# GpSimd splits each half of a weight matrix into high and low parts in four pieces in place of one

## The chip, the cores and the metric

One core of one Trainium2 chip. The metric is the device time of one execution in microseconds (us), the median of several runs; lower is better.

## What is computed

A chain of four stages over 1250 nodes with 1024 numbers each, each stage with a layer norm ahead of it and a residual addition behind:

```python
x = x + relu(A_norm @ (layernorm(x) @ W) + b)            # GCN, 40000 edges
x = x + gates(layernorm(x))                              # one LSTM step with h = c = 0: gates i, c, o
h = relu(y @ W_self0 + mean(y) @ W_neigh0 + b0)          # y = layernorm(x); SAGE layer 1
x = x + (h @ W_self1 + mean(h) @ W_neigh1 + b1)          # SAGE layer 2
x = x + sum_e weight_e * (layernorm(x) @ expert_w[e] + expert_b[e])   # 8 experts, soft gate
```

Every matrix is 1024x1024 in float32. A product is made from high and low parts: a number is rounded to the format of the tensor engine (high), and what the rounding leaves is kept as a second number (low); high x high, high x low and low x high are added.

## The kernel before

The 1250 rows are ten tiles of 125. A weight matrix is worked in two halves of 512 columns; a half is a tile of 128 partitions x 4096 elements (8 chunks of the contraction x 512). There are 32 such halves, numbered n: 0 and 1 the GCN's, 2 to 7 the LSTM's three gates in two halves, 8 to 15 the two SAGE layers' (neighbours, self; two halves each), 16 to 31 the experts'. A pass of TensorE multiplies all ten tiles with one half: 240 matmuls of L1053.

**GpSimd** makes the parts. Two arenas in SBUF, n % 2, hold w_hi, w_lo and w_raw (w_lo and w_raw lie in the same place). `weights` (L464) waits until TensorE has ended pass n - 2 (semaphore pass_done), loads w_raw by a DMA from GpSimd's own queue (L469), waits for it, and calls `split` (L457): a cast of the whole half into w_hi (L459), a wait of GpSimd for that cast (semaphore w_hi_made, L460), a subtraction w_raw - w_hi into w_lo (L461), which raises w_ready. Halves 0 and 1 are loaded by the SP queue. Half 0 is split at L479; half 1 is split in two parts of 128x2048, written out by hand at L482 to L490, of which the first raises part_ready, so that TensorE can begin with it. SAGE's and the experts' halves are split in loops (`Fori`), with n made from the loop's variable.

**VectorE** has, beside it:
- in the histogram stage (about 26 to 222 us), for each of 160 groups of edges two one-hot tiles hot_k (L723), for every eighth group two tiles hot_p as well (L722), and an addition into counts (L732, from PSUM). TensorE multiplies the one-hots (L1043); in between, from the third tile on, it does the GCN's products. L782 on: the degrees.
- in the GCN's aggregation (about 250 to 393 us), a tile at a time: tmp (L857, from PSUM; L861, both inputs in SBUF), xo = max(tmp, 0) + xo (L864), and for the second half g_lo (L842, both inputs in SBUF). ScalarE waits for xo before it makes g_hi and then the next tile's adjacency a_hi (L570).
- norms: statistics L816 to L819, then xin or yn (L830, SBUF to SBUF). TensorE transposes that tile (L1064), ScalarE and VectorE make xt_hi and xt_lo (L876), and TensorE multiplies.
- the LSTM's gates: sum with the bias (L901, from PSUM), then tmp x cell (L927, L931), xo = tmp + xo (L934).
- SAGE: z_lo (L882), tmp (L953, L960), xo (L965 in layer 1, L968 in layer 2).
- experts: acc = ps * weight + acc (L996).

**The SP queue** loads the residual tile xo (L336), stores it (L340), loads the bias (L330) and the input tiles of the next norm, in an order written out by hand; there are two buffers xo, so the load for tile t + 2 waits for the store of tile t. TensorE's results go through a ring of five PSUM banks, freed by VectorE.

Of the kernel before, what the change touches and what calls it, by code (L numbers as in the profile page):

```python
# [5 lines left out]
F32 = mybir.dt.float32  # L6
# [4 lines left out]
ALU = mybir.AluOpType  # L11
# [7 lines left out]
KC = DIM // 128  # L19
# [10 lines left out]
SAGE_LAYERS = 2  # L30
THRESHOLD = 0.1
EXACT = 4096


RING = 5
# [28 lines left out]
def build(nc, x, src_c, dst_c, dst_g, gcn_w, gcn_b, lstm_w, lstm_b, sage_wn, sage_ws, sage_b,  # L64
# [6 lines left out]
    with ctx:  # L71
# [13 lines left out]
        def sem(name):  # L85
            return ctx.enter_context(nc.semaphore(name))
# [5 lines left out]
        def at(name, shape, dt, offset):  # L92
            t = nc.alloc_sbuf_tensor_at(name, shape, dt, offset=offset)
            n = 1
            for d in shape[1:]:
                n *= d
            used[name] = offset + n * mybir.dt.size(dt)
            return t
# [15 lines left out]
        w_hi = [at(f"w_hi{i}", [128, KC, HALF], F32R, W0 + i * 32768) for i in range(2)]  # L114
        w_lo = [at(f"w_lo{i}", [128, KC, HALF], F32R, W0 + i * 32768 + 16384) for i in range(2)]
        w_raw = [at(f"w_raw{i}", [128, KC, HALF], F32, W0 + i * 32768 + 16384) for i in range(2)]
# [118 lines left out]
        gcn_w_landed = [sem(f"gcn_w_landed{i}") for i in range(2)]  # L235
        w_turn = sem("w_turn")
        w_hi_made = sem("w_hi_made")
        part_hi_made = sem("part_hi_made")
        part_ready = sem("part_ready")
        w_ready = sem("w_ready")  # L240
        pass_done = sem("pass_done")
# [206 lines left out]
        @block.gpsimd  # L448
        def _(pool):
            nc.gpsimd.iota(iota[:], [[1, WCOLS]], base=0, channel_multiplier=0,  # L450
                           allow_small_or_imprecise_dtypes=True).then_inc(iota_done, 1)
            nc.gpsimd.iota(row_no[:], [[0, 1]], base=0, channel_multiplier=1,
                           allow_small_or_imprecise_dtypes=True).then_inc(iota_done, 1)
            nc.gpsimd.iota(steps_r[:], [[WIN, MAX_ROUNDS]], base=WIN, channel_multiplier=0,
                           allow_small_or_imprecise_dtypes=True).then_inc(iota_done, 1)

            def split(n, i):  # L457

                nc.gpsimd.tensor_copy(w_hi[i][:], w_raw[i][:]).then_inc(w_hi_made, 1)  # L459
                pool.wait_ge(w_hi_made, n + 1)  # L460
                nc.gpsimd.tensor_tensor(out=w_lo[i][:], in0=w_raw[i][:], in1=w_hi[i][:].bitcast(F32),  # L461
                                        op=ALU.subtract).then_inc(w_ready, 1)

            def weights(n, i, source, landed):  # L464


                pool.wait_ge(pass_done, n - 1)
                pool.sem_inc(w_turn, 1)
                pool.dma_start(w_raw[i][:], source).then_inc(w_landed[i], 16)  # L469
                pool.wait_ge(w_landed[i], landed)  # L470
                pool.sem_inc(w_turn, 1)
                split(n, i)

            def half(w, h):
                return w[:, bass.ds(h * HALF, HALF)].rearrange("(k p) n -> p k n", p=128)

            nc.gpsimd.memset(counts[:].bitcast(I32), 0).then_inc(zeroed, 1)
            pool.wait_ge(gcn_w_landed[0], 16)
            split(0, 0)  # L479

            pool.wait_ge(gcn_w_landed[1], 16)
            first, rest = slice(0, KC // 2), slice(KC // 2, KC)  # L482
            nc.gpsimd.tensor_copy(w_hi[1][:, first], w_raw[1][:, first]).then_inc(part_hi_made, 1)
            pool.wait_ge(part_hi_made, 1)
            nc.gpsimd.tensor_tensor(out=w_lo[1][:, first], in0=w_raw[1][:, first], in1=w_hi[1][:, first].bitcast(F32),
                                    op=ALU.subtract).then_inc(part_ready, 1)
            nc.gpsimd.tensor_copy(w_hi[1][:, rest], w_raw[1][:, rest]).then_inc(w_hi_made, 1)
            pool.wait_ge(w_hi_made, 2)
            nc.gpsimd.tensor_tensor(out=w_lo[1][:, rest], in0=w_raw[1][:, rest], in1=w_hi[1][:, rest].bitcast(F32),
                                    op=ALU.subtract).then_inc(w_ready, 1)  # L490

            pool.wait_ge(dmax_ready, 1)
            nc.gpsimd.partition_all_reduce(dmax_all[:], dmax[:], P, bass.bass_isa.ReduceOp.max).then_inc(dmax_done, 1)
            for n in range(N_LSTM, N_SAGE[0]):
                h, g = divmod(n - N_LSTM, 3)
                weights(n, n % 2, half(lstm_w[g], h), 16 * (n // 2))
            for layer in range(SAGE_LAYERS):
                with pool.Fori(0, HALVES) as h:
                    for i, w in enumerate((sage_wn[layer], sage_ws[layer])):
                        weights(N_SAGE[layer] + 2 * h + i, i, half(w, h), 16 * (N_SAGE[layer] // 2) + 16 * h)  # L500
            with pool.Fori(0, EXPERTS) as e:
                for h in range(HALVES):
                    source = expert_w[bass.ds(e, 1), :, h * HALF:(h + 1) * HALF].rearrange(
                        "e (k p) n -> p (e k) n", p=128)
                    weights(N_MOE + 2 * e + h, h, source, 16 * (N_MOE // 2) + 16 * e)
# [169 lines left out]
        def _(dve):  # L675
# [35 lines left out]
            def load_starts(first, n):  # L711
                _, values = nc.values_load_multi_w_load_instructions(
                    addr[0:1, bass.ds(first, n)], engines=[mybir.EngineType.DVE], min_val=0, max_val=NODES * TILES,
                    skip_runtime_bounds_check_because="VectorE clamps the offsets where it makes them")
                return values
# [77 lines left out]
            dve.wait_ge(dmax_done, 1)  # L793
            step(V.tensor_scalar(big_i[:], dmax_all[0:1, :], float(EXACT), None, ALU.is_gt))
            dve.sem_inc(big_ready, 1)
# [500 lines left out]
```

## Time and profile before

| what | us |
|---|---|
| median of 3 runs | 2540.44 (2537.97 to 2547.55) |
| span of the profiled execution | 2525.3 |
| TensorE busy in matmuls | 2274.4 (90%) |
| VectorE busy | 824.6 (33%) |
| ScalarE busy | 492.2 (19%) |
| GpSimd busy | 439.2 (17%) |

The profiled execution's own total is not listed beside its span; the median of the runs is 15.1 us above the span. Busy time on VectorE counts an instruction from its start to its end, with whatever it waits for in between. Places in the trace are given in us from the span's start. The page's chain of work that ended last goes for 68% of the span through TensorE, for 18% through DMAs and for 8% through VectorE.

### The profile page before, as it was taken

How to read it: one execution, taken by the hardware profiler on the slowest of the kernel's cores; microseconds unless marked ns; L12 is line 12 of the kernel's file. 1: busy time of each engine (PE TensorE's matmuls, PEld its weight loads, DVE VectorE, ACT ScalarE, POOL GpSimd, SP SyncE). 2: the span in 40 equal slices, each digit the busy share in tenths (PEclk: the TensorE clock that was granted, in tenths of full speed). 3: DMA queues.
4: the chain of work that ended last, by engine and by line, in shares of the span. 5: the costliest groups of instructions: out<-in, count | busy, mean ns of one | idle time of the engine just before them, and what ended most of it. 6: DMA issues, size and time to landing. Idle time of an engine off the chain costs nothing.

```text
span 2525.3 us, 24642 instructions
## 1 busy us (share of the span) xinstructions
PE 2274.4 (90%) x9830; PEld 1779.0 (70%) x9830; DVE 824.6 (33%) x1575; ACT 492.2 (19%) x829; POOL 439.2 (17%) x105
## 2 busy tenths in 40 slices
PE   1899775998994899989999998999999999999998
PEld 0577564776773777767877776866777777777777
DVE  6998535443343611122221215712111111111111
ACT  2896442310111221122221222200000000000000
POOL 4000102222220220210212200231222232222220
PEclk9999897999997899999999998998999999999999
DMA  3001322113112221212322223100001100000002
GB/s 92 27 33 69 97 91 102 61 53 99 42 58 92 87 80 50 76 48 96 112 74 82 69 67 127 43 34 0 34 33 45 55 33 33 33 33 33 33 33 81
DMA packets 52931, 154.27 MB, mean 61 GB/s; under 512 B 3340, under 2 KB 3797, under 8 KB 52713
## 3 DMA queue, kind: packets, MB, share of 16 engines
q1 hardware_dynamic: 36998, 90.09, 10.9%
q0 software_dynamic: 15840, 62.92, 7.2%
q8 instruction: 61, 1.00, 0.2%
q14 instruction: 32, 0.26, 0.0%
HBM read 124.27 MB, written 28.73 MB: 61 GB/s over the span
## 4 chain that ended last, share of the span: by engine, by line
PE 68%; DMA 18%; DVE 8%; ACT 2%; issue 2%; SPq 1%; DVEq 0%; ACTq 0%
PE ps L1053 58%; DMA x_d<-xo 7%; DMA a<-counts_d 5%; PE ps L1134 3%; PE ps L1136 2%; ACT a_hi L570 2%; PE ps L1064 2%; DMA xin<-x_d 2%; DVE hot_k L723 1%; PE ps L1249 1%; DVE counts L732 1%; DVE xo L934 1%; DMA bias<-lstm_b 1%; DVE xin L830 1%; PE ps L1166 1%
## 5 line engine op out<-in xcount | busy, mean ns | idle before, releaser
L1053 PE MATMUL ps<-w_hi,xt_hi 128*125 128x512 f32 x2560 | 1033.6, 404 | 49.5 <-DVE xt_lo L876 26.8
L1053 PE MATMUL ps<-w_lo,xt_hi 128*125 128x512 f32 x2560 | 1017.4, 397 | 0.0
L1053 PE MATMUL ps<-w_hi,xt_lo 128*125 128x512 f32 x2560 | 1015.7, 397 | 0.0
L1053 PEld LDWEIGHTS ps<-w_hi,xt_hi 128*125 128x125 f32 x2560 | 480.3, 188 | 174.5 <-issue 46.1
L1053 PEld LDWEIGHTS ps<-w_hi,xt_lo 128*125 128x125 f32 x2560 | 479.2, 187 | 121.7
L1053 PEld LDWEIGHTS ps<-w_lo,xt_hi 128*125 128x125 f32 x2560 | 479.8, 187 | 112.3
L996 DVE SCALAR_TENSOR_TENSOR acc<-ps,lg,acc 125x512 f32<-125x512 f32 x160 | 120.1, 751 | 743.4 <-PE ps L1053 742.8
L461 POOL TENSOR_TENSOR w_lo<-w_raw,w_hi 128x4096 fp32r<-128x4096 f32 x31 | 280.5, 9049 | 11.1 <-issue 8.5
L1134 PE MATMUL ps<-z_hi,a_hi 125*125 125x512 f32 x400 | 166.2, 415 | 37.1 <-ACT a_hi L570 35.4
L459 POOL CAST w_hi<-w_raw 128x4096 fp32r<-128x4096 f32 x31 | 111.9, 3609 | 313.7 <-DMA w_raw<-expert_w 137.5
L570 ACT ACTIVATE a_hi<-a 125x1250 fp32r<-125x1250 uint16 x40 | 102.6, 2565 | 326.7 <-DMA a<-counts_d 326.7
L1136 PE MATMUL ps<-z_lo,a_hi 125*125 125x512 f32 x360 | 147.9, 411 | 0.0
L469 POOL DMA_DIRECT2D w_raw<-expert_w x16 | 14.4, 900 | 686.8 <-PEq L1259 422.7
L1043 PE MATMUL ps<-hot_k,hot_p 125*125 125x250 bf16 x320 | 69.4, 303 | 70.6 <-DVE hot_k L723 34.9
L1134 PEld LDWEIGHTS ps<-z_hi,a_hi 125*125 125x125 f32 x400 | 77.8, 195 | 68.0 <-issue 28.0
L1043 PEld LDWEIGHTS ps<-hot_k,hot_p 125*125 125x125 bf16 x320 | 42.2, 150 | 103.1 <-issue 68.2
L1134 PE MATMUL ps<-g_hi,a_hi 125*125 125x512 f32 x200 | 82.0, 410 | 18.7 <-ACT a_hi L570 16.6
L517 ACT ACTIVATE dist<-iota,src_p 125x125 bf16<-125x125 bf16 x280 | 94.9, 390 | 17.7 <-DVEq L705 17.7
L723 DVE TENSOR_SCALAR hot_k<-iota,key 125x250 bf16<-125x250 bf16 x320 | 91.7, 324 | 0.2 <-issue 0.2
L960 DVE TENSOR_TENSOR tmp<-ps,tmp 125x512 f32<-125x512 f32 x40 | 27.7, 691 | 190.2 <-PE ps L1053 190.2
L953 DVE SCALAR_TENSOR_TENSOR tmp<-ps,deg_inv,bias 125x512 f32<-125x512 f32 x40 | 30.0, 751 | 174.2 <-PE ps L1144 174.2
L882 DVE TENSOR_TENSOR z_lo<-ps,z_hi 125x512 fp32r<-125x512 f32 x40 | 27.6, 691 | 168.6 <-ACT z_hi L602 168.6
(138 smaller groups left out, 1425.8 us busy)
## 6 DMA issues: line engine op xcount, KB each, us to landing
w_raw<-expert_w POOLq DMA_DIRECT2D x16, 2048.0 KB, 8.6
x_d<-xo SPq DMA_DIRECT2D x60, 250.0 KB
w_raw<-lstm_w POOLq DMA_DIRECT2D x6, 2048.0 KB, 11.2
a<-counts_d SPq DMA_DIRECT2D x40, 305.2 KB
xo<-x_d SPq DMA_DIRECT2D x40, 250.0 KB
xin<-x_d SPq DMA_DIRECT2D x18, 500.0 KB
w_raw<-sage_wn POOLq DMA_DIRECT2D x4, 2048.0 KB, 10.6
w_raw<-sage_ws POOLq DMA_DIRECT2D x4, 2048.0 KB, 11.6
```

The costliest lines, as they stand in the source:

```text
L459: nc.gpsimd.tensor_copy(w_hi[i][:], w_raw[i][:]).then_inc(w_hi_made, 1)
L461: nc.gpsimd.tensor_tensor(out=w_lo[i][:], in0=w_raw[i][:], in1=w_hi[i][:].bitcast(F32), op=ALU.subtract).then_inc(w_ready, 1)
L517: last = act.activation(dist[:, m % 3, c, :], iota[:, 0:P], ACT.Abs, scale=-1.0, bias=src_p[:, 2 * n + c:2 * n + c + 1])
L570: act.activation(a_hi[t % 2][:], source.rearrange("p (d b) -> p b d", b=TILES), ACT.Copy).then_inc(a_ready, 1)
L723: last = V.tensor_scalar(hot_k[:, slot, c, :], iota[:], key[:, col], None, ALU.is_equal)
L953: V.scalar_tensor_tensor(tmp[t % 2][:], bank(ja)[0:P, :], deg_inv[:, t:t + 1], bias[:], ALU.mult, ALU.add).then_inc(ps_free, 1)
L996: V.scalar_tensor_tensor(part, ps[b][0:P, :], lg[:, t, bass.ds(e, 1)], part, ALU.mult, ALU.add).then_inc(ps_free, 1)
L1043: last = mm(hist_ps[b][0:P, 0:WCOLS], hot_p[:, slot, c, 0:P], hot_k[:, slot, c, :], start=c == 0, stop=c == 1)
L1053: last = mm(dst[0:P, :], xt[:, t, k, :], w[i][:, k, :], start=k == 0 and n == 0, stop=k == KC - 1 and n == 2)
L1064: last = nc.tensor.transpose(dst[:, k * P:(k + 1) * P], y[:, c * 128:(c + 1) * 128], ident[:])
L1134: mm(dst[0:P, :], a_hi[t % 2][:, b, :], hi[:, b, :], start=b == 0, stop=False)
L1136: mm(dst[0:P, :], a_hi[t % 2][:, b, :], lo[:, b, :], start=False, stop=False)
```

## The change

`split` makes a half in four pieces of two chunks (128x1024): cast, wait, subtract, four times over. The semaphore w_hi_made is counted in pieces. w_ready is raised by the last subtraction. Half 1 goes through the same function, with part_ready raised by the second piece's subtraction; its own semaphore part_hi_made is gone.

```diff
+PIECES = 4
...
-        part_hi_made = sem("part_hi_made")
...
-            def split(n, i):
-
-                nc.gpsimd.tensor_copy(w_hi[i][:], w_raw[i][:]).then_inc(w_hi_made, 1)
-                pool.wait_ge(w_hi_made, n + 1)
-                nc.gpsimd.tensor_tensor(out=w_lo[i][:], in0=w_raw[i][:], in1=w_hi[i][:].bitcast(F32),
-                                        op=ALU.subtract).then_inc(w_ready, 1)
+            def split(n, i, halfway=False):
+
+                for c in range(PIECES):
+                    k = slice(c * KC // PIECES, (c + 1) * KC // PIECES)
+                    nc.gpsimd.tensor_copy(w_hi[i][:, k], w_raw[i][:, k]).then_inc(w_hi_made, 1)
+                    pool.wait_ge(w_hi_made, PIECES * n + c + 1)
+                    low = nc.gpsimd.tensor_tensor(out=w_lo[i][:, k], in0=w_raw[i][:, k], in1=w_hi[i][:, k].bitcast(F32),
+                                                  op=ALU.subtract)
+                    if halfway and c == PIECES // 2 - 1:
+                        low.then_inc(part_ready, 1)
+                low.then_inc(w_ready, 1)
...
             pool.wait_ge(gcn_w_landed[1], 16)
-            first, rest = slice(0, KC // 2), slice(KC // 2, KC)
-            nc.gpsimd.tensor_copy(w_hi[1][:, first], w_raw[1][:, first]).then_inc(part_hi_made, 1)
-            pool.wait_ge(part_hi_made, 1)
-            nc.gpsimd.tensor_tensor(out=w_lo[1][:, first], in0=w_raw[1][:, first], in1=w_hi[1][:, first].bitcast(F32),
-                                    op=ALU.subtract).then_inc(part_ready, 1)
-            nc.gpsimd.tensor_copy(w_hi[1][:, rest], w_raw[1][:, rest]).then_inc(w_hi_made, 1)
-            pool.wait_ge(w_hi_made, 2)
-            nc.gpsimd.tensor_tensor(out=w_lo[1][:, rest], in0=w_raw[1][:, rest], in1=w_hi[1][:, rest].bitcast(F32),
-                                    op=ALU.subtract).then_inc(w_ready, 1)
+            split(1, 1, halfway=True)
```

## Rows read from the trace of the kernel before

**Rows 1.** The page, part 1: busy us, share of the span, instructions of each engine.
```profile
PE 2274.4 (90%) x9830; PEld 1779.0 (70%) x9830; DVE 824.6 (33%) x1575; ACT 492.2 (19%) x829; POOL 439.2 (17%) x105
```

**Rows 2.** Groups of GpSimd's instructions: count, busy us, mean ns, idle before.
```profile
L461 POOL TENSOR_TENSOR w_lo<-w_raw,w_hi 128x4096 fp32r<-128x4096 f32 x31 | 280.5, 9049 | 11.1 <-issue 8.5
...
L489 POOL TENSOR_TENSOR w_lo<-w_raw,w_hi 128x2048 fp32r<-128x2048 f32 x1 | 4.6, 4554 | 0.1
```

**Rows 3.** Timeline, GpSimd and VectorE, 36 to 63 us: start, duration, instruction, [idle before].
```profile
36.23 3.60 POOL L459 CAST w_hi<-w_raw 128x4096 fp32r<-128x4096 f32 x1 [29.08 <-DMA w_raw<-gcn_w]
...
36.60 3.50 DVE L723 TENSOR_SCALAR hot_k<-iota,key 125x250 bf16<-125x250 bf16 x2
39.91 8.85 POOL L461 TENSOR_TENSOR w_lo<-w_raw,w_hi 128x4096 fp32r<-128x4096 f32 x1
...
40.34 8.47 DVE L722 TENSOR_SCALAR hot_p<-iota,src_p 125x125 bf16<-125x125 bf16 x1
48.71 1.88 POOL L483 CAST w_hi<-w_raw 128x2048 fp32r<-128x2048 f32 x1
48.73 1.95 DVE L723 TENSOR_SCALAR hot_k<-iota,key 125x250 bf16<-125x250 bf16 x1
...
62.19 0.47 DVE L723 TENSOR_SCALAR hot_k<-iota,key 125x250 bf16<-125x250 bf16 x2
...
62.91 0.47 DVE L723 TENSOR_SCALAR hot_k<-iota,key 125x250 bf16<-125x250 bf16 x2
```

**Rows 4.** The chain of waits in order of time: start, us, what.
```profile
275.70 8.35 DVE xo L864
...
429.76 8.42 DVE xin L830
...
547.73 3.57 DVE tmp L931
...
551.32 9.44 DVE xo L934
...
564.99 6.48 DMA x_d<-xo
...
608.93 8.50 DVE xo L934
...
736.88 9.42 DVE xo L934
...
842.66 8.21 DVE xin L830
...
1839.56 56.08 PE ps L1053 x240
```

**Rows 5.** Timeline of TensorE, where it stood idle in the LSTM's gates.
```profile
618.08 0.79 PE L1053 MATMUL ps<-w_hi,xt_hi 128*125 128x512 f32 x1 [9.79 <-DVE tmp L901]
635.21 0.50 PE L1053 MATMUL ps<-w_hi,xt_hi 128*125 128x512 f32 x1 [3.17 <-DVE cell L901]
```

**Rows 6.** Timeline of GpSimd, splits of the LSTM's halves.
```profile
274.58 8.91 POOL L461 TENSOR_TENSOR w_lo<-w_raw,w_hi 128x4096 fp32r<-128x4096 f32 x1 [8.52 <-issue]
...
425.11 3.60 POOL L459 CAST w_hi<-w_raw 128x4096 fp32r<-128x4096 f32 x1 [9.12 <-DMA w_raw<-lstm_w]
...
547.14 3.60 POOL L459 CAST w_hi<-w_raw 128x4096 fp32r<-128x4096 f32 x1 [10.95 <-DMA w_raw<-lstm_w]
```

**Rows 7.** Timeline of GpSimd in the experts' loop: a load's issue.
```profile
1896.45 0.90 POOL L469 DMA_DIRECT2D w_raw<-expert_w  x1 [35.26 <-PEq L1259]
```

**Rows 8.** The chain of waits in the SAGE layers.
```profile
1072.87 2.84 DVE xo L965
...
1267.57 3.90 DVE xo L968
...
1293.38 0.70 DVE xo L968
```

## The prediction

> **What bounds the kernel now.** I read the page first. TensorE is busy 90% of a span of 2525.3 us and GpSimd 17% [rows 1], so by shares alone GpSimd looks free. The groups of GpSimd give the price of a split: a subtraction of 128x4096 takes 9.05 us on the mean, one of 128x2048 4.55 us [rows 2]; the casts ahead of them take 3.60 and 1.88 us in the timeline, which I read next, GpSimd beside VectorE [rows 3]. Two VectorE one-hots of 125x250 take 0.47 us when undisturbed (62.19). While GpSimd casts or subtracts, the same instruction takes as long as GpSimd's: the pair of 36.60 takes 3.50 us and ends at 40.10, just past the cast's end at 39.83; the one-hot of 40.34 takes 8.47 us and ends at 48.81, just past the subtraction's end at 48.76. So VectorE stands still until one GpSimd instruction ends, and then gets in.
>
> The chain of waits says which of these stops cost time [rows 4]: xo at 275.70 (8.35 us), xin at 429.76 (8.42), xo at 551.32 (9.44), at 608.93 (8.50), at 736.88 (9.42), xin at 842.66 (8.21). Undisturbed, an xo takes 0.70 us (1293.38 [rows 8]). TensorE feels some of them: it stands idle 9.79 us at 618.08 and 3.17 at 635.21 [rows 5]. In the experts' loop, the last third of the span, the chain is TensorE alone, passes of 56.08 us end to end [rows 4], and nothing can be gained.
>
> **The change part by part.**
> Removed: 31 pairs of a cast and a subtraction of 128x4096 and two pairs of 128x2048. Added: 32 splits of four pairs of 128x1024. Length: from the two sizes of each [rows 2, 3] a cast costs 0.15 us plus 0.84 us per 1024 elements, so about 1.02 us, and a subtraction 0.05 to 0.2 plus 2.12 to 2.25, so about 2.36 us. A piece is 1.02 + 0.08 (the gap between cast and subtraction, 39.83 to 39.91 [rows 3]) + 2.36 = 3.46 us, four pieces 13.8 us where a split takes 12.7: some 1.1 us longer.
>
> Cover of that 1.1 us: after a load is landed and split, GpSimd waits again, 35 us in the experts' loop [rows 7], with the next matrix not needed before TensorE's pass ends. Behind a longer split on GpSimd's queue stand only that wait and the next load, which hang on TensorE. I cost it at nothing. If the cover were gone it would be at most 31 x 1.1 = 34 us. The semaphore part_hi_made vanishes and the four more waits per split are on GpSimd alone.
>
> **What moves** is when VectorE gets in: a stop ends after at most one piece's subtraction, 2.36 us, in place of up to 9.05. Stop by stop, on the chain:
> - Histogram, 36.2 to 61.7. At the handover from cast to subtraction two one-hots got through (36.60, x2), from subtraction to cast one (40.34 ends, 48.73 is stopped again for 1.95) [rows 3]. A group of edges needs two one-hots. In all, the one-hots of four groups get through in the stretch (counted over its VectorE rows, of which rows 3 show the first three and those behind the last stop). With pieces of 3.46 us one group goes through per piece: eight in some 28 us. Four or five groups more at VectorE's free pace of 0.72 us (62.19 to 62.91 [rows 3]) are 3 to 3.5 us, less 2 us by which the two splits end later: 1.5 us gained (0 to 3).
> - xo at 275.70. The subtraction began 8.52 us after its cast, at 274.58, with no releaser in the trace [rows 6]. The first piece's cast ends 2.58 us sooner (3.60 - 1.02), at 263.5; late by the same 8.52, its subtraction runs from 272.0 to 274.4 and the second one from 275.5 to 277.9. The xo of 275.70 is stopped to 277.9 and ends at 278.6 in place of 284.05. Each tile here has three operations with two inputs in SBUF, and the next ones meet pieces 3 and 4, so I take 5 us (3 to 7).
> - xin at 429.76. It comes 4.65 us after the cast at 425.11 [rows 6]. The second piece's subtraction starts 3.46 + 1.02 + 0.08 = 4.56 after it and ends at 6.9: xin then ends 0.6 us on, at 7.5. Now it ends at 438.18, 13.1 after the cast's start: 5.6 us gained. The twin at 842.66 gives 5.6 again, 11.2 together (8 to 15; the upper end if both slip in ahead of the second subtraction, the margin being 0.1 us).
> - xo at 551.32. Now its cast starts at 547.14 [rows 6]; the product tmp ahead of it waits for the cast, then xo for the whole subtraction, until 560.77. With pieces: the tmp of 547.73 gets in at 548.2, xo after the first subtraction at 551.2, and ends at 551.9. The second tile's two operations cost a stop each, so the store that went out at 564.99 goes out at about 557.8: 7.2 us earlier. The stores and loads of this gate follow each other at some 6.8 us a tile (6.48 and the issue [rows 4]), so the shift is kept. The xo at 608.93 then comes at about 602, ahead of the cast, but the load of the next matrix now collides with other tiles' stores and loads, and the last two tiles meet the pieces. TensorE can give back its idleness of 9.79 + 3.17 us [rows 5] and little more. I take 9.5 us for the two stops (6 to 14).
> - xo at 736.88: as 551.32, without a second stop: 7.2 us (5 to 9).
> - The two graph layers: xo of 1072.87 took 2.84, of 1267.57 3.90 [rows 8] in place of 0.70. The first was stopped by a cast and may meet the first subtraction instead: 0 to 2 us. The second, and a third like it in the last layer, lose up to 3.2 us now and up to 2.36 then, by their place in the pieces some 1 us: 2.2 us gained each at best. I take 3.5 (1 to 6).
> The sum is 1.5 + 5 + 11.2 + 9.5 + 7.2 + 3.5 = 37.9 us. The span is 2525.3; the median of the runs is 2540.44, 15.1 more, which I take for what lies around the span and leave as it is (the profiled execution's own total isn't listed). 2540.4 - 37.9 = 2502.5. The lower ends of the terms add to 23 us, the upper to 54: 2517 and 2486.
>
> A rule weighed: at 48.8, between a subtraction and the next cast with no semaphore between them, a one-hot did get through [rows 3]. I build on that row. The Trainium skill (GPSIMD Engine Reference, Instruction dispatch) says that a GpSimd core starts the next instruction as soon as it has finished its share of this one, other cores still writing; by that, the port need not come free there. By it the sum would be 37.9 - 9.5 = 28.4 us (rival B). The trace has the one place, and there the page does not hold for the port.
>
> **The rivals.**
> A. The gains are taken up again, because the chain of stores and loads (6.8 us a tile) or TensorE was nearly as late as VectorE, and later pieces stop the operations behind. For: three operations per tile need the way in the first aggregation, two in the last gate. Against: the idle gaps of TensorE [rows 5] are mostly explained by the stops. Half of the sum stays: 2540 - 19 = 2521.
> B. VectorE gets in only at cast to subtraction, where a semaphore separates them. A stop then lasts up to 2.36 + 1.02 = 3.4 us, and the histogram gains nothing: 8 stops on the chain (six of rows 4, two of rows 8) x 1.0 + 1.5 = 9.5 us less, 2512.
> C, slower. Nothing is handed over inside a split: GpSimd, with four times the instructions queued, keeps the way from the first cast to the last subtraction. A stop then ends with the split, 1.1 us later than now: 6 x 1.1 = 7 us for the stops of rows 4. The xo of 1072.87, which now waits for a cast only [rows 8], would wait for all four pieces, 10 us more. The histogram loses the groups that get through now, 3 us, and 2 us of length. 7 + 10 + 5 = 22 us: 2562. It decides if no VectorE instruction of the new trace gets in between two pieces, and turns the sign as soon as this holds for most of the splits. Against it: VectorE did get in at 39.83 and 48.76 [rows 3].
> D. The change does nothing, as GpSimd is off the path by its share of 17%: 2540. Against it: the six rows of the chain.
>
> **How the numbers follow.** The forecast's mechanism with most of the sum 0.66; A 0.14; B 0.10; C 0.05; D 0.05. A change under 0.5% (12.7 us) is about what a measurement can't tell from none. Faster takes the forecast, B and most of A: 0.89. Same: D and a little of A, 0.07. Slower: C less its small end, 0.04. The range takes in the terms' ends and, above, A's 2521: 2486 to 2522.
>
> **What would show it.** In the trace after: GpSimd with 256 or so instructions of 128x1024, near 1.02 and 2.36 us; no VectorE instruction of 0.7 us lasting over 3.2 us; the idle gaps of 8 to 10 us at TensorE shrunk to 2 to 4; the experts' passes at 56 us as before. I am wrong if the stops still last 8 us (C), if TensorE waits on w_lo, or if the last gate's chain of stores starts no earlier.

## The result and the profile after

The first measurement gave 2486.02 us (2480.29 to 2488.85, 4 runs) against 2543.99 us before (2537.97 to 2548.66, 4 runs), a ratio of 0.9768 (95% interval 0.9745 to 0.9791). Five more rounds (r5 below) gave 2485.37 against 2531.32 us, 0.9818 (0.9798 to 0.9839). The changed kernel came out the same both times; the kernel before did not. Its 42 executions beside the experiments lie between 2524.2 and 2550.8 us, with a median of 2536.0, and the four of the first set all lie above that median. The two measurements leave a gain of 46 to 58 us. Set against the median of the 42, the nine executions of the changed kernel (median 2485.4) give 50.6 us, and I take some 46 to 51. Those nine lie within 9 us of each other (2480.3 to 2488.9), the 42 within 27.

The page of the profile after: part 1, and the two groups of GpSimd.

```profile
PE 2268.7 (91%) x9830; PEld 1773.5 (71%) x9830; DVE 779.5 (31%) x1575; ACT 492.2 (20%) x829; POOL 481.3 (19%) x295
...
L463 POOL TENSOR_TENSOR w_lo<-w_raw,w_hi 128x1024 fp32r<-128x1024 f32 x128 | 310.2, 2423 | 19.1 <-issue 8.8
L461 POOL CAST w_hi<-w_raw 128x1024 fp32r<-128x1024 f32 x128 | 142.3, 1112 | 321.4 <-DMA w_raw<-expert_w 139.3
```

The span is 2482.8 us where it was 2525.3. Against [rows 1], GpSimd is busy 42 us longer (439.2 to 481.3) and VectorE 45 us less, with the same 1575 instructions: what went is time in which its instructions stood waiting.

The timeline of GpSimd and VectorE in the histogram stage, where [rows 3] had 3.50 and 8.47 us:

```profile
37.63 1.04 POOL L461 CAST w_hi<-w_raw 128x1024 fp32r<-128x1024 f32 x1 [30.48 <-DMA w_raw<-gcn_w]
38.76 2.39 POOL L463 TENSOR_TENSOR w_lo<-w_raw,w_hi 128x1024 fp32r<-128x1024 f32 x1
...
38.00 0.95 DVE L720 TENSOR_SCALAR hot_k<-iota,key 125x250 bf16<-125x250 bf16 x2
39.20 2.02 DVE L719 TENSOR_SCALAR hot_p<-iota,src_p 125x125 bf16<-125x125 bf16 x1
41.12 1.10 DVE L720 TENSOR_SCALAR hot_k<-iota,key 125x250 bf16<-125x250 bf16 x1
...
49.35 3.15 DVE L720 TENSOR_SCALAR hot_k<-iota,key 125x250 bf16<-125x250 bf16 x2
52.76 3.15 DVE L720 TENSOR_SCALAR hot_k<-iota,key 125x250 bf16<-125x250 bf16 x2
```

The reader sees one pair of one-hots per piece, starts 3.41 us apart (49.35, 52.76): the first of the pair waits for the subtraction, the second for the cast.

The chain of waits in order of time, which answers to [rows 4] and [rows 8]:

```profile
430.89 0.79 DVE xin L827
...
470.36 56.06 PE ps L1050 x240
...
544.73 2.58 DVE tmp L928
547.33 1.42 DVE xo L931
548.77 5.84 DMA x_d<-xo
...
604.16 1.07 DVE xo L931
...
641.79 56.06 PE ps L1050 x240
...
716.54 2.59 DVE tmp L928
719.16 1.42 DVE xo L931
720.59 5.62 DMA x_d<-xo
...
813.07 2.81 DVE xin L827
...
967.11 56.06 PE ps L1050 x240
...
1034.89 2.40 DVE xo L962
```

No stop of VectorE on the chain of this trace is longer than 2.81 us (2.86 in r5's); they were 8.2 to 9.4. TensorE's idle 9.79 us of [rows 5] is gone, and of the 3.17 us 2.14 are left:

```profile
613.37 0.50 PE L1050 MATMUL ps<-w_hi,xt_hi 128*125 128x512 f32 x1 [2.14 <-DVE cell L898]
```

**Stage by stage.** The marks are the starts of the first aggregation product, of the first transposition of an xin, and of the first full pass of the LSTM (478.57 in the trace before), of its second half (663.66), of SAGE's second half (1005.14) and of the experts' second half (1632.44). Each number is the mean of two profiled executions, before and r1, after and r5.

| stretch | before | after | gained | forecast |
|---|---|---|---|---|
| start to aggregation (histogram) | 249.9 | 248.7 | 1.2 | 1.5 |
| aggregation, to the first xin | 159.8 | 158.1 | 1.7 | 5 |
| first norm and pass | 71.0 | 63.4 | 7.6 | 5.6 |
| LSTM, three passes | 185.4 | 171.1 | 14.2 | 9.5 |
| last gate, second norm, half of SAGE 1 | 342.0 | 327.5 | 14.5 | 12.8 |
| rest of SAGE, first experts | 628.8 | 622.3 | 6.5 | 3.5 |
| experts to the end | 891.0 | 891.9 | -0.9 | 0 |
| span | 2527.9 | 2483.1 | 44.9 | 37.9 |

Two traces a side are few: in one stretch the two of the same kernel differ by up to 4.3 us (the fifth, after and r5). Traces of other runs below (r4, r7, r8, r9) have a stretch's own halves either whole or in four pieces. With them there are four a side, and the second to the sixth stretch gain 2.7, 8.1, 13.7, 14.8 and 4.7 us: the sixth, SAGE, is the one that shrinks.

### The profile page after: what moved, and what is told of

The parts are those of the page before. It is cut to its first block, busy times and chain, and to the rows that moved or that the text cites. A ratio compares the mean times of both kernels' runs of the same rounds, so it can differ in the third digit from the quotient of the medians.

```text
span 2482.8 us, 24892 instructions
## 1 busy us (share of the span) xinstructions
PE 2268.7 (91%) x9830; PEld 1773.5 (71%) x9830; DVE 779.5 (31%) x1575; ACT 492.2 (20%) x829; POOL 481.3 (19%) x295
## 4 chain that ended last, share of the span: by engine, by line
PE 68%; DMA 19%; DVE 6%; issue 2%; ACT 2%; SPq 1%; DVEq 0%; ACTq 0%
PE ps L1050 59%; DMA x_d<-xo 9%; DMA a<-counts_d 5%; PE ps L1131 3%; PE ps L1133 2%; ACT a_hi L567 2%; DMA xin<-x_d 2%; PE ps L1061 1%; DVE hot_k L720 1%; PE ps L1246 1%; DVE counts L729 1%; DMA bias<-lstm_b 1%; DMA xin<-h_d 1%; PE ps L1040 1%; PE ps L1163 1%
## 5 line engine op out<-in xcount | busy, mean ns | idle before, releaser
L463 POOL TENSOR_TENSOR w_lo<-w_raw,w_hi 128x1024 fp32r<-128x1024 f32 x128 | 310.2, 2423 | 19.1 <-issue 8.8
L461 POOL CAST w_hi<-w_raw 128x1024 fp32r<-128x1024 f32 x128 | 142.3, 1112 | 321.4 <-DMA w_raw<-expert_w 139.3
L1131 PEld LDWEIGHTS ps<-z_hi,a_hi 125*125 125x125 f32 x400 | 76.9, 192 | 63.4 <-issue 26.2
L1133 PEld LDWEIGHTS ps<-z_lo,a_hi 125*125 125x125 f32 x360 | 69.7, 193 | 16.5
```

The lines of the kernel that those rows point to most:

```text
L461: nc.gpsimd.tensor_copy(w_hi[i][:, k], w_raw[i][:, k]).then_inc(w_hi_made, 1)
L463: low = nc.gpsimd.tensor_tensor(out=w_lo[i][:, k], in0=w_raw[i][:, k], in1=w_hi[i][:, k].bitcast(F32), op=ALU.subtract)
L1131: mm(dst[0:P, :], a_hi[t % 2][:, b, :], hi[:, b, :], start=b == 0, stop=False)
L1133: mm(dst[0:P, :], a_hi[t % 2][:, b, :], lo[:, b, :], start=False, stop=False)
```

## The experiments

All times stand beside runs of the kernel before on the same chip.

**r1, the kernel before again.** No edit.

> The kernel before, unchanged. In the two profiles the change took 42.5 us off the span, in the medians 58 us; the profiled execution of the kernel after lies 1.7 us under its own time, that of before 15 us under the median. Theory 1 (stops of VectorE, and executions that differ): a span of before is normally about 2540 us, 1 to 2 us under its time, the profile of before was of a quick execution, and some of its stops fall in other places from one execution to the next. So spans here between 2525 and 2548 and a new profile in which the stops sum to more. Theory 2 (a cost outside the span, such as loading code): spans stay at 2525 and the time lies 15 us above each.

2532.64 us (2525.19 to 2542.66, 10 runs), ratio 0.9992 (0.9972 to 1.0013). Every run here lists its span: the time is 1.6 to 1.7 us longer than it, in all 10 runs and in the 42 of the kernel before. Theory 2 falls. The profile repeats the stops to within 1.5 us (429.76: 8.42, here 433.79: 8.49). Both profiled executions (spans of 2525.3 and 2530.5 us) are shorter than most, so no trace shows what the stops are in a long one. The granted clock does go with the time: over these 52 runs it lies between 0.953 and 0.962 of full speed, lower in the longer ones (correlation -0.83). Which of the two causes the other, and what differs from one execution to the next, stays open.

**r2, r3: two and eight pieces.**

```diff
-PIECES = 4
+PIECES = 2        # r2; 8 in r3
```

> Two pieces per split (128x2048). Theory 1: a stop lasts up to 4.55 us, so the gain is between none and that of four pieces: 20 to 40 us under before, 2505 to 2525 us. If nothing is handed over between a subtraction and the next cast (rival B), a stop lasts up to 6.5 us and the gain is 10 to 20 us. If the gain came from anything but the length of one GpSimd instruction (a threshold), it would be all 58 us or nothing.

2500.43 us (2497.72 to 2506.15), ratio 0.9867 (0.9838 to 0.9896). The gain of 36 us is one of the 20 to 40 expected. The time is 5 us below the expected range, which was reckoned from a slower kernel before than the 2536.0 us measured beside it.

> Eight pieces per split (128x512), each about 0.6 us cast and 1.3 us subtraction; a split about 16.5 us. Theory 1: stops of at most 1.3 us, but the histogram stage's two splits are some 5 us longer: 2475 to 2488 us, a little under the change. Rival (the number of handovers costs more than their length): slower than the change by 5 to 20 us.

2469.60 us (2467.93 to 2470.35), ratio 0.9741 (0.9716 to 0.9766): faster than the change, and below the range that I gave. With one, two, four and eight pieces the ratio is 1, 0.987, 0.982 and 0.974: time falls with the length of one GpSimd instruction at each step, with no threshold. In the eight-piece trace the three LSTM passes take 169.04 us and the chain there is TensorE's alone. A view of the busy time in that stretch shows something that the stops did to TensorE beside its idle time. These are the kernel before, the change and eight pieces, each in its own stretch of three passes:

```profile
478.57:663.66 185.09, 171.22 (x721) 134.98 (x721) 67.62 (x61) 25.29 (x40) 41.07 (x9) 0.97 0.21 66
```
```profile
470.36:641.79 171.43, 168.38 (x720) 133.15 (x721) 56.41 (x61) 25.30 (x40) 48.02 (x27) 1.00 0.22 72
```
```profile
463.86:632.90 169.04, 168.13 (x720) 133.24 (x721) 44.96 (x61) 25.31 (x40) 52.41 (x51) 1.00 0.22 73
```

The columns are the stretch, its length, busy us of PE, PEld, DVE, ACT and POOL with their counts, granted clock, DMA share and GB/s. The granted clock was 0.97 before and 1.00 after: part of the stretch before ran at the lower of the two levels, and its 720 matmuls are busy 2.8 us longer. That part is the 11 us from 613 to 624 us, with a mean granted clock of 0.53; TensorE had stood idle 9.79 us up to 618.08. The 2.8 us are not a cost in time of their own: the chain of waits there goes through DMAs and VectorE until the bias has landed, and from the first operation that uses it to the end of the stretch both traces take 29.2 us:

```profile
627.38 7.06 DMA bias<-lstm_b
634.46 0.70 DVE cell L901
```
```profile
605.55 7.05 DMA bias<-lstm_b
612.62 0.70 DVE cell L898
```

The first pair is from the trace before, where the stretch ends at 663.66, the second from that of the change, where it ends at 641.79.

**r4, r12: only halves 0 and 1 in pieces** (four and eight), the others whole. The lines below are r4's; r12 has `PIECES = (8, 1, 1, 1)` in the form of r7's edit.

```diff
-                for c in range(PIECES):
+                pieces, made = (PIECES, PIECES * n) if isinstance(n, int) and n < 2 else (1, n + 2 * PIECES - 2)
+                for c in range(pieces):
...
```

> Pieces only for halves 0 and 1 (histogram stage), all others whole as before. Theory 1, by the two profiles: the histogram stage gives 1 to 2 us, so 2538 to 2546 us, no difference that can be measured. Rival: the part of the 58 us that the profiles do not show lies here, and the time falls by 15 us.

2531.94 us (2517.97 to 2542.29, 10 runs), ratio 0.9984 (0.9960 to 1.0009): no difference that can be told, as forecast; the rival's 15 us are not there.

> Eight pieces for halves 0 and 1 alone, all others whole as before. By the traces eight pieces start the aggregation 6.9 us earlier than before: 5 to 8 us faster than before. If the GCN's stage waits the lead away on its chain of stores and loads, less.

2530.44 us (2518.47 to 2538.13, 10 runs), ratio 0.9976 (0.9950 to 1.0001), on the edge of what can be told. In the traces the aggregation starts at 243.2 us in r12, where it started at 249.9 before and at 247.7 in r4, so the histogram's lead of 6.6 us is there. How much of it reaches the end can't be told from these runs.

**r5, the change again.** No edit.

> The changed kernel again, against the kernel before in five rounds. The executions of the kernel before spread over 24 us (2525 to 2549, median 2536 of 19), and its first four were drawn from the upper part. Theory 1 (the change is worth what the two traces show, 42 us, plus some us of clock lost in the stops that varies): ratio 0.978 to 0.984, a median of about 2486 against 2536, and a narrower spread than before's, under 15 us. Rival (the first 58 us are its worth): ratio 0.977 or under.

2485.37 us (2483.09 to 2488.05), ratio 0.9818 (0.9798 to 0.9839), inside what theory 1 expected. The rival, that the first 58 us are its worth, falls. The five executions lie within 5 us of each other, a narrower spread than before's, as expected.

**r6, the cast whole and only the subtraction in four.**

```diff
-                for c in range(PIECES):
-                    k = slice(c * KC // PIECES, (c + 1) * KC // PIECES)
-                    nc.gpsimd.tensor_copy(w_hi[i][:, k], w_raw[i][:, k]).then_inc(w_hi_made, 1)
-                    pool.wait_ge(w_hi_made, PIECES * n + c + 1)
+                nc.gpsimd.tensor_copy(w_hi[i][:], w_raw[i][:]).then_inc(w_hi_made, 1)
+                pool.wait_ge(w_hi_made, n + (1 if isinstance(n, int) and n == 0 else 2))
+                for c in range(PIECES):
+                    k = slice(c * KC // PIECES, (c + 1) * KC // PIECES)
                     low = nc.gpsimd.tensor_tensor(...)
...
```

Half 1, whose lines are not shown, keeps its two casts of 128x2048, with two subtractions behind each.

> The cast of a half stays whole, only the subtraction is made in four pieces, one behind the other with no semaphore between them. Theory 1 (VectorE gets in at the end of any GpSimd instruction): most of the gain, as the stops by subtractions shrink to 2.4 us and only those by casts stay at 3.6: 2486 to 2500 us. Rival B (it gets in only where GpSimd waits for a semaphore): the four subtractions act as one, 2530 to 2545 us, and the trace shows stops of 8 to 9 us as before.

2496.60 us (2492.31 to 2500.47), ratio 0.9866 (0.9841 to 0.9891). Its timeline, GpSimd and VectorE in the aggregation:

```profile
273.94 10.73 POOL L474 TENSOR_TENSOR w_lo<-w_raw,w_hi 128x1024 fp32r<-128x1024 f32 x4 [7.72 <-issue]
275.64 1.24 DVE L870 SCALAR_TENSOR_TENSOR xo<-tmp,xo 125x512 f32<-125x512 f32 x1 [3.04 <-DMA xo<-x_in]
...
277.67 1.99 DVE L848 SCALAR_TENSOR_TENSOR g_lo<-z_raw,dinv,g_hi 125x512 fp32r<-125x512 f32 x1 [0.79 <-ACT g_hi L592]
...
280.36 2.08 DVE L867 SCALAR_TENSOR_TENSOR tmp<-z_raw,dinv,tmp 125x512 f32<-125x512 f32 x1
282.47 2.75 DVE L870 SCALAR_TENSOR_TENSOR xo<-tmp,xo 125x512 f32<-125x512 f32 x1
```

Four subtractions stand in one merged row (273.94 to 284.67), with no semaphore between them, and three operations of VectorE with two inputs in SBUF end inside it, at 276.88, 279.66 and 282.44; the fourth ends just behind it. Rival B is refuted: VectorE gets in between two GpSimd instructions that no semaphore separates. What is lost against the change, about 11 us, goes with the whole casts (a tmp at 539.13 waits 3.64 us, one at 717.07 3.78): between the traces the LSTM's three passes have 6.5 us of it (177.6 us for 171.1).

**r7, r8, r9: where the gain lies.** The split takes its number of pieces by stage: halves 0 and 1, LSTM, SAGE, experts.

```diff
-PIECES = 4
+PIECES = (4, 4, 4, 1)     # r7; (2, 4, 1, 1) in r8, (2, 1, 4, 1) in r9
...
-                split(n, i)
+                split(n, i, PIECES[stage], PIECES[stage] * n + BEFORE[stage] - PIECES[stage] * STARTS[stage])
```

> Four pieces for halves 0 to 15, the sixteen halves of the experts whole. Theory 1: in the experts VectorE never needs GpSimd's way except for the norm of the first fused pass (yn, 7.53 us at 1589 in the trace before), which was hidden: 2482 to 2490 us, as the change. Rival (the shorter stops in the experts' stage carry part of it): 5 us or more slower than the change.

2485.10 us (2481.82 to 2490.15), ratio 0.9822 (0.9796 to 0.9848): the sixteen halves of the experts give nothing, as forecast.

> Four pieces only for the LSTM's halves 2 to 7 (those that meet the GCN's aggregation and the gates); halves 0 and 1 in two pieces each, the rest whole. Half 8, which stops the last gate at 736.88, is not among them. By the traces up to the pass that begins at 663.66, halves 2 to 7 give 8 + 14 = 22 us: 2508 to 2518 us.

2503.88 us (2501.27 to 2509.33), ratio 0.9894 (0.9868 to 0.9921): 27 us, and 4 us below the expected range. More than the 22 that the traces up to 663.66 gave, which its own trace does not explain by a stop (the stop of 9.44 us is at 718.10, as before). That trace has 21 us in the stretches where its halves are in pieces (157.9, 63.7 and 173.5 us), none in the fifth (342.0), and 4 in SAGE (624.7 for 628.8), where nothing was changed: TensorE is busy 580.7 us there, in the two traces before 585.7 and 587.0.

> Four pieces only for halves 8 to 15, which stop the last gate (736.88), the next norm (842.66) and the SAGE layers; halves 0 and 1 in two pieces each, the rest whole. Theory 1 (each stop counts by itself): the stages after the pass that begins at 663.66 gave 15 + 6 = 21 us between the traces, and together with the 27 us of halves 2 to 7 alone this makes the whole 46: 2508 to 2516 us where before stands at 2531 to 2536. Rival (the gains overlap, one stage's lead is waited away in the next): together with halves 2 to 7 they make clearly more or less than 46.

2517.73 us (2507.14 to 2523.97), ratio 0.9918 (0.9883 to 0.9953): 20 us, the time 2 us above the expected range. The two parts make 27 + 20 = 47 us and the whole made 46. The intervals of the parts allow some 11 us either way, so the sum alone proves little; the stretches say more. In r9's trace the second to the fourth are as long as before (160.6, 70.7 and 185.3 us), the fifth and sixth as short as in the change (326.6 and 621.7). A stretch gains by the halves split in it, whatever the others do: the stops count one by one, and a lead gained in one stage is kept in the next.

**r10, r11: further along the same line.** Eight pieces for halves 0 to 15; in r11 halves 0 and 1 in sixteen pieces of 128x256.

```diff
-PIECES = 4
+PIECES = (8, 8, 8, 1)     # r10; (16, 8, 8, 1) in r11
...
+                    cols = slice(0, HALF) if pieces <= KC else slice(c % 2 * HALF // 2, (c % 2 + 1) * HALF // 2)
```

> Eight pieces for halves 0 to 15, the experts' halves whole. Theory 1: as eight pieces everywhere, 2466 to 2472 us; the experts' splits stop nothing that counts. Rival: 5 us more or less.

2473.19 us (2461.95 to 2475.62), ratio 0.9753 (0.9718 to 0.9788), the same as eight pieces everywhere as far as these runs can tell (1 us above the expected range).

> As the last one, but halves 0 and 1 in sixteen pieces of 128x256. In the histogram stage eight pieces put the first product of TensorE at 78.6 us in place of 84 to 85: VectorE's one-hots get through about every 1.9 us. With sixteen a piece lasts about 1.1 us and a group of one-hots still goes through at each, so VectorE nears its free pace, but the two splits last some 36 us. Theory 1: 0 to 3 us faster than eight pieces, 2464 to 2470 us. Rival (GpSimd's own length begins to count, the products wait for w_lo): 3 us or more slower, with TensorE waiting on GpSimd.

2476.36 us (2467.13 to 2481.43), ratio 0.9759 (0.9716 to 0.9802). Its trace has the first product at 73.6 us (78.6 with eight, 84.9 in the change), and no wait of TensorE for GpSimd, so the rival's reason falls. The time is 6 us above what theory 1 gave and 3 us above r10's, as the rival had it, but within the scatter of both: neither gain nor loss can be told. The best version is eight pieces, and whether the experts' halves are in pieces makes no difference that these runs can tell.

## Why the forecast was off

The mechanism was right: a VectorE instruction of certain kinds stops until the GpSimd instruction in progress ends, on these six places of the chain it costs time, and shorter instructions shorten it. The time was forecast at 2502.5 us, 16.5 above the result.

**The step that failed is the size of the sum.** It had 37.9 us. The traces show 44.9, the repeat 46, the first measurement 58. Between the traces the terms that were too small are the LSTM's (4.7 us short), SAGE's (3.0), the first norm's (2.0) and the last gate's with the second norm (1.7); the aggregation's was 3.3 too large. The rest of the 58 us is in no stop that a trace shows: before's first four executions have a median of 2544.0 us, while its two profiled ones took 2529.6 on the mean. The sum had no term for that. Whether part of it belongs to the change, whose executions spread less, stays open.

Point by point:

- **The base was misread, at little cost in the number.** I put the 15.1 us between the profiled span and the median down to "what lies around the span". The runs show 1.7 us there (r1). The other 13.4 us were the distance between one short execution and the median of three longer ones, of a kernel whose executions lie up to 27 us apart. As a base, 2540.4 is 4.4 us above the kernel's median of 2536.0; from 2536.0 the sum leads to 2498.1 us, still 12 above the result. Added to the profiled execution's own time it would have led to 2525.3 + 1.7 - 37.9 = 2489 us, but that would have been luck, a short execution of one kernel against the median of the other.
- **The LSTM's term was mis-sized: 9.5 forecast, 14.2 measured.** Its first half held: the store that left at 564.99, 86.4 us after its pass began, leaves at 548.77, 78.4 after (8.0 us sooner, forecast 7.2). Of the second stop I took only 2.3 us, since the load of the next matrix was to collide with other tiles' transfers. It does (stores of 7.54 and 8.57 us in place of some 6.5), but it did so before as well (11.59 us at 592.46). The eighth tile's xo, which was stopped for 8.50 us, now runs at 587.38, 8.4 us ahead of the cast, in 0.69 us, and the ninth and tenth meet short pieces (2.60 us at 597.26, 1.07 at 604.16). The bias load behind them starts 135.2 us after the pass began in place of 148.8. So the second stop gave 5.6 us in this pair of traces. The lower clock adds nothing here, as shown under r3.
- **The aggregation's term was too large: 5 forecast, 1.7 measured** (2.7 over four traces a side; single ones differ by up to 2.7 us, so the size is rough). The stop itself came as worked out: the subtraction again starts 8.75 us late, the xo ends at 278.85 (forecast 278.6, before 284.05):

```profile
274.33 1.49 POOL L461 CAST w_hi<-w_raw 128x1024 fp32r<-128x1024 f32 x1
...
276.32 2.53 DVE L861 SCALAR_TENSOR_TENSOR xo<-tmp,xo 125x512 f32<-125x512 f32 x1 [1.39 <-DMA xo<-x_in]
```

But the 5.2 us did not pass on. The chain of this stage after the change is one store behind the other with hardly a gap, from 264.48 on at some 7.1 us a tile, up to 320.50:

```profile
264.48 6.86 DMA x_d<-xo
271.82 6.39 DMA x_d<-xo
279.00 6.51 DMA x_d<-xo
...
299.95 6.63 DMA x_d<-xo
```

The store at 299.95 answers to that at 301.58 before. This is rival A, true for one stage only: the SP queue's store and load cycle was next in line, 1 to 3 us behind.
- **The first norm gave 7.6 us for 5.6**, and it depends on the execution. The xin that I saw stopped by the second subtraction slipped in ahead of it in the trace after (0.79 us at 430.89); in r5's it was stopped (2.50 us at 427.42), and the stretch is 3.0 us longer there (64.9 us for 61.9). Its twin at 813.07 was stopped (2.81), as forecast. I had named this margin of 0.1 us.
- **The last gate** gave 8.05 us at its second store (86.85 after the pass's start before, 78.80 after) for a forecast of 7.2, and the xin of the norm behind it shrank by 5.4 (8.21 to 2.81) for 5.6.
- **SAGE gave 6.5 for 3.5**, or 4.7 over four traces a side. In layer 2 the xo ahead of each load of counts, 3.90 and 3.60 us before, take 1.82 and 1.29 in the trace after and are not among the long steps of its chain: 2.1 and 2.3 us, the 2.2 each that I had given as the best case. The rest is not found in a stop. TensorE is busy 2.7 us less in this stretch (583.7 for 586.4 on the mean), but traces with the same halves whole differ by more (580.7 in r8, 587.0 in r1), so whether that is the change's doing stays open.
- **The histogram** gave 1.2 for 1.5, with the first cast 1.4 us later in the trace after (37.63 for 36.23), and one group per piece as worked out.
- **The longer splits** cost nothing (r7: the same time with the experts' splits whole), and no wait of TensorE for GpSimd is in any trace. Rival C is refuted by the trace after, where VectorE gets in between the pieces of one split, D by the result, B by r6.

## What to carry to other kernels

An engine that is busy 17% of the time can still hold another engine's way: look in the timeline for instructions whose duration is that of a neighbour's instruction rather than their own, and ask the chain which of them count. Where a long instruction can't be moved away, cutting it is cheap (GpSimd is busy 1.3 us longer per split here) and the gain grows as the piece shrinks; what stays is the next chain behind, here a queue of stores. And before a difference is forecast, see by how much the kernel differs from itself: a profile belongs beside its own run's time, and two sets of executions of the kernel before, four and eight of them, have medians 12.7 us apart (2543.99 and 2531.32), a quarter of this gain.

## What was not expected of the hardware

- Not every VectorE instruction is stopped. In the trace after, while GpSimd subtracts, the first statistics of a norm (L813, one input in SBUF) take their usual 0.69 us at 428.70, a tmp with one input in PSUM (L854) takes 0.74 us, as ever, and the next tmp, with both in SBUF (L858), 2.07 in place of 0.75:

```profile
279.83 2.78 POOL L463 TENSOR_TENSOR w_lo<-w_raw,w_hi 128x1024 fp32r<-128x1024 f32 x1
280.31 0.74 DVE L854 SCALAR_TENSOR_TENSOR tmp<-ps,dinv,bias 125x512 f32<-125x512 f32 x1
281.09 2.07 DVE L858 SCALAR_TENSOR_TENSOR tmp<-z_raw,dinv,tmp 125x512 f32<-125x512 f32 x1
```

- The handover works both ways. A cast of 128x1024 takes 1.03 us, and 1.49 to 1.52 us where an operation of VectorE (0.69 to 0.75 us) had got in ahead of it (274.33 above), so GpSimd waits in its turn. The mean cast is 1.11 us in the change. The costs of a subtraction by size were close to linear: 9.05 us for 4096 elements a partition, 4.54 for 2048, 2.42 for 1024, 1.31 for 512, 0.74 for 256.
- The first subtraction after the reduction across partitions at 230 to 242 us starts 7 to 10 us late in every trace (8.52 before, 8.75 after, 7.72 in r6, 9.96 in r5), whatever its size, while the cast ahead of it starts as soon as its load has landed. The Trainium skill (GPSIMD Engine Reference, Instruction dispatch) tells of about 6 us for the first call after new code has been loaded on GpSimd; these rows are longer, and no run here separates that cause from another.
- Executions of one kernel lie up to 27 us (1%) apart, and the granted clock goes with the time.
